# Moving the second norm's variance and Newton step from VectorE to GpSimd in a vision block with top-1 experts

### Which function is being tuned?

```python
def _layernorm(x, axis=-1, eps=1e-05):
    m = jnp.mean(x, axis=axis, keepdims=True)
    v = jnp.var(x, axis=axis, keepdims=True)
    return (x - m) / jnp.sqrt(v + eps)
...
def _L0_ffn_ref(x, W1, b1, Wg, bg, Wd, bd):          # 64 channels, 256 hidden, 8 experts
    ...
    H = jax.nn.gelu(xf @ W1 + b1, approximate=False)
    probs = jax.nn.softmax((H @ Wg + bg) / TEMP, axis=-1)
    assign = jnp.argmax(probs, axis=-1)
    out = jnp.zeros_like(xf)
    for e in range(Wd.shape[0]):
        y = H @ Wd[e] + bd[e]
        sel = (assign == e)[:, None]
        out = out + jnp.where(sel, probs[:, e:e + 1] * y, 0.0)
...
h = _L0_tok_ref(x, ...)                               # dynamic 3x3 convolution, x is (4, 64, 64, 64)
h = jnp.concatenate([cls_tok for each image, h], axis=1)
h = h + _L0_attn_ref(_layernorm(h), ...)              # state-space scan, both directions
h = h + _L0_ffn_ref(_layernorm(h), ...)               # the second norm is this one
```

### Which lines change?

VectorE now makes the negated sum of each group in one operation, and no mean. ScalarE squares 64·h − sum, which is 64 times the deviation, and sums it. GpSimd scales that by 1/64³ to the variance, raises it to the power −½ and does the Newton step, in six operations between its two trees, into two alternating `fac` tiles. VectorE only multiplies by the factor. `TPB` is 4, as `TILES` is, so the trees and their two `ms` buffers stay as they were.

```diff
-        stat = [sb(f"stat{n}", [128, 4, TPI]) for n in range(2)]
+        stat = [sb(f"stat{n}", [128, 2, TPI]) for n in range(2)]
-        fac = sb("fac", [128, 3, TPI])
+        fac = [sb(f"fac{n}", [128, 4, TPI]) for n in range(2)]
...
                 def squares(i):
-                    act.wait_ge(meaned, i + 1)
+                    act.wait_ge(summed, i + 1)
                     if i >= 2:
-                        act.wait_ge(varied, i - 1)
+                        act.wait_ge(factored, i - 1)
...
-                        last = nc.scalar.activation(sq[0:P, i % 2, t, :], hs[i % NH][0:P, t, :], ACT.Square, bias=stat[i % 2][0:P, 1, t:t + 1],
-                                                    accum_out=stat[i % 2][0:P, 2, t:t + 1])
+                        last = nc.scalar.activation(sq[0:P, i % 2, t, :], hs[i % NH][0:P, t, :], ACT.Square, scale=float(F),
+                                                    bias=stat[i % 2][0:P, 0, t:t + 1], accum_out=stat[i % 2][0:P, 1, t:t + 1])
...
-                def mean(i):
+                def minus_sum(i):
                     v.wait_ge(rested, i + 1)
...
-                    nc.vector.tensor_reduce(st[0:P, 0, 0:T], hs[i % NH][0:P, 0:T, :], AX.X, ALU.add).then_inc(sums, 1)
-                    v.wait_ge(sums, i + 1)
-                    nc.vector.tensor_scalar(st[0:P, 1, 0:T], st[0:P, 0, 0:T], -1.0 / F, None, ALU.mult).then_inc(meaned, 1)
+                    if i >= 2:
+                        v.wait_ge(squared, i - 1)
+                    nc.vector.tensor_reduce(stat[i % 2][0:P, 0, 0:T], hs[i % NH][0:P, 0:T, :], AX.X, ALU.add,
+                                            negate=True).then_inc(summed, 1)
...
-                def variance(i):
-                    v.wait_ge(squared, i + 1)
...
-                    nc.vector.tensor_scalar(st[0:P, 3, 0:T], st[0:P, 2, 0:T], 1.0 / F, LN_EPS, ALU.mult, ALU.add).then_inc(varied, 1)
...
                 def normalise(i):
                     P, T = rows(i), groups(i)
-                    v.wait_ge(powered, i + 1)
-                    nc.vector.tensor_tensor(corr, guess, guess, ALU.mult).then_inc(newton, 1)
-                    v.wait_ge(newton, 4 * i + 1)
-                    nc.vector.tensor_tensor(corr, corr, var, ALU.mult).then_inc(newton, 1)
-                    v.wait_ge(newton, 4 * i + 2)
-                    nc.vector.tensor_scalar(corr, corr, -0.5, 1.5, ALU.mult, ALU.add).then_inc(newton, 1)
-                    v.wait_ge(newton, 4 * i + 3)
-                    nc.vector.tensor_tensor(factor, guess, corr, ALU.mult).then_inc(newton, 1)
-                    v.wait_ge(newton, 4 * i + 4)
+                    v.wait_ge(factored, i + 1)
...
-                def power(i):
+                def factor(i):
...
+                    pool.wait_ge(squared, i + 1)
+                    if i >= 2:
+                        pool.wait_ge(normed, i - 1)
+                    nc.gpsimd.tensor_scalar(var, stat[i % 2][0:P, 1, 0:T], 1.0 / F ** 3, LN_EPS, ALU.mult, ALU.add).then_inc(newton, 1)
+                    pool.wait_ge(newton, 5 * i + 1)
+                    nc.gpsimd.tensor_tensor(guess, var, half[0:P, 0:T], ALU.pow).then_inc(newton, 1)
+                    pool.wait_ge(newton, 5 * i + 2)
+                    nc.gpsimd.tensor_tensor(corr, guess, guess, ALU.mult).then_inc(newton, 1)
+                    pool.wait_ge(newton, 5 * i + 3)
+                    nc.gpsimd.tensor_tensor(corr, corr, var, ALU.mult).then_inc(newton, 1)
+                    pool.wait_ge(newton, 5 * i + 4)
+                    nc.gpsimd.tensor_scalar(corr, corr, -0.5, 1.5, ALU.mult, ALU.add).then_inc(newton, 1)
+                    pool.wait_ge(newton, 5 * i + 5)
+                    nc.gpsimd.tensor_tensor(out, guess, corr, ALU.mult).then_inc(factored, 1)
...
-                    if there(i):
-                        tree(i, 0)
+                    now = batches(i) if there(i) else 0
+                    for k in range((now + 1) // 2):
+                        tree(i, k)
                     if there(i + 3):
-                        power(i + 3)
-                    if there(i) and batches(i) > 1:
-                        tree(i, 1)
+                        factor(i + 3)
+                    for k in range((now + 1) // 2, now):
+                        tree(i, k)
```

More of the change, by code:

```diff
@@ L1209, in experts @@
     TPI = 2 * TILES
+    TPB = 4
+    NB = TPI // TPB
     GATE = 11
@@ L1248, in experts @@
         gs = sb("gs", [128, 4, TPI])
[L1249 to L1252, removed]
+        ms = [sb(f"ms{n}", [128, TPB, EX * F]) for n in range(NB)]
+        s4 = sb("s4", [128, TPB, 4 * F])
+        s2 = sb("s2", [128, TPB, 2 * F])
+        s1 = sb("s1", [128, TPB, F])
         picked = [sb(f"picked{n}", [128, TPI, F]) for n in range(2)]
@@ L1257, in experts @@
         consts, filled = sem("consts"), sem("filled")
-        turned_in, rested, meaned, squared = sem("turned_in"), sem("rested"), sem("meaned"), sem("squared")
-        sums, varied, powered, newton, normed = sem("sums"), sem("varied"), sem("powered"), sem("newton"), sem("normed")
+        turned_in, rested, summed, squared = sem("turned_in"), sem("rested"), sem("summed"), sem("squared")
+        newton, factored, normed = sem("newton"), sem("factored"), sem("normed")
         turned_out, u_high, u_made = sem("turned_out"), sem("u_high"), sem("u_made")
@@ L1293, in batches @@
         def batches(i):
-            return 1 if is_cls(i) else 2
+            return 1 if is_cls(i) else NB
         with nc.Block() as block:
@@ L1477, in rest @@
                     if i >= NH:
-                        act.wait_ge(reduced, 2 * (i - NH) + 2)
+                        act.wait_ge(reduced, NB * (i - NH + 1))
                     P, n = rows(i), 128 * columns(i)
@@ L1504, in multiply @@
                     n = TPI * i + t
-                    b = 2 * i + t // TILES
+                    b = NB * i + t // TPB
                     P = rows(i)
@@ L1509, in multiply @@
                         v.wait_ge(dv, GATE * (i + 1))
-                    if t % TILES == 0 and b >= 2:
-                        v.wait_ge(halved, b - 1)
-                    nc.vector.tensor_tensor(ms[b % 2][0:P, t % TILES, :].rearrange("p (e f) -> p e f", e=EX), pE[n % 3][0:P],
+                    if t % TPB == 0 and b >= NB:
+                        v.wait_ge(halved, b - NB + 1)
+                    nc.vector.tensor_tensor(ms[b % NB][0:P, t % TPB, :].rearrange("p (e f) -> p e f", e=EX), pE[n % 3][0:P],
                                             gate[i % 2][0:P, t, :].unsqueeze(2).broadcast_to([P, EX, F]), ALU.mult).then_inc(chosen, 1)
@@ L1519, in part @@
                                             ALU.subtract).then_inc(parted, 1)
-                def mean(i):
+                def minus_sum(i):
                     v.wait_ge(rested, i + 1)
                     P, T = rows(i), groups(i)
-                    st = stat[i % 2]
-                    nc.vector.tensor_reduce(st[0:P, 0, 0:T], hs[i % NH][0:P, 0:T, :], AX.X, ALU.add).then_inc(sums, 1)
-                    v.wait_ge(sums, i + 1)
-                    nc.vector.tensor_scalar(st[0:P, 1, 0:T], st[0:P, 0, 0:T], -1.0 / F, None, ALU.mult).then_inc(meaned, 1)
+                    if i >= 2:
+                        v.wait_ge(squared, i - 1)
+                    nc.vector.tensor_reduce(stat[i % 2][0:P, 0, 0:T], hs[i % NH][0:P, 0:T, :], AX.X, ALU.add,
+                                            negate=True).then_inc(summed, 1)
                 def low(i):
@@ L1532, in low @@
                     nc.vector.tensor_tensor(u[i % 2][1][:, c], pXU[:, c], u[i % 2][0][:, c], ALU.subtract).then_inc(u_made, 1)
-                def variance(i):
-                    v.wait_ge(squared, i + 1)
-                    P, T = rows(i), groups(i)
-                    st = stat[i % 2]
-                    nc.vector.tensor_scalar(st[0:P, 3, 0:T], st[0:P, 2, 0:T], 1.0 / F, LN_EPS, ALU.mult, ALU.add).then_inc(varied, 1)
                 def normalise(i):
                     P, T = rows(i), groups(i)
-                    var = stat[i % 2][0:P, 3, 0:T]
-                    guess, corr, factor = (fac[0:P, n, 0:T] for n in range(3))
-                    v.wait_ge(powered, i + 1)
-                    nc.vector.tensor_tensor(corr, guess, guess, ALU.mult).then_inc(newton, 1)
-                    v.wait_ge(newton, 4 * i + 1)
-                    nc.vector.tensor_tensor(corr, corr, var, ALU.mult).then_inc(newton, 1)
-                    v.wait_ge(newton, 4 * i + 2)
-                    nc.vector.tensor_scalar(corr, corr, -0.5, 1.5, ALU.mult, ALU.add).then_inc(newton, 1)
-                    v.wait_ge(newton, 4 * i + 3)
-                    nc.vector.tensor_tensor(factor, guess, corr, ALU.mult).then_inc(newton, 1)
-                    v.wait_ge(newton, 4 * i + 4)
+                    v.wait_ge(factored, i + 1)
                     if i >= 1:
                         v.wait_ge(turned_out, i)
```

(21 more changed lines are left out.)

### Where does the old version spend its time?

How to read it: one execution, slowest core, us unless ns; L and a number is a source line. 1 busy time by engine, 2 the same in 40 slices (tenths; PEclk the granted TensorE clock), 3 DMA queues, 4 the chain that set the end, 5 groups by cost and what they waited for, 6 DMA issues and landing times. The chain is left out here.

```text
span 714.3 us, 9724 instructions
## 1 busy us (share of the span) xinstructions
PE 609.4 (85%) x3015; PEld 435.9 (61%) x3015; DVE 546.8 (77%) x1050; ACT 265.3 (37%) x689; POOL 385.2 (54%) x477
## 2 busy tenths in 40 slices
PE   0799899939957999999836988888988888899995
PEld 0477677736646878787623655556655555566563
DVE  7688888874976778888535888888888788888864
ACT  2222322226631222222346544555444455554310
POOL 1789999310540333333441566765676566657656
PEclk9999999988958999999956999999999999999998
DMA  6200000000000000000000000000000000000001
GB/s 239 46 1 0 0 1 1 0 0 1 0 1 0 1 0 1 0 0 1 0 0 1 2 15 16 16 15 0 16 16 16 16 16 16 16 0 16 15 16 29
DMA packets 13011, 9.75 MB, mean 14 GB/s; under 512 B 4396, under 2 KB 12716, under 8 KB 12716
## 3 DMA queue, kind: packets, MB, share of 16 engines
q1 hardware_dynamic: 12956, 9.28, 4.2%
q10 hardware_dynamic: 16, 0.00, 0.0%
HBM read 5.08 MB, written 4.20 MB: 13 GB/s over the span
## 5 line engine op out<-in xcount | busy, mean ns | idle before, releaser
L1372 PE MATMUL ex_pE<-ex_WdP,ex_hid 128*128 128x512 f32 x774 | 203.9, 406 | 0.0
L1372 PEld LDWEIGHTS ex_pE<-ex_WdP,ex_hid 128*128 128x128 f32 x774 | 139.6, 189 | 43.3 <-issue 8.1
L1673 POOL TENSOR_TENSOR ex_s<-ex_ms 128x1024 f32<-128x1024 f32 (+1 forms) x33 | 77.4, 2345 | 111.7 <-DVE ex_ms L1512 111.7
L1512 DVE TENSOR_TENSOR ex_ms<-ex_pE,ex_gate 128x512 f32<-128x512 f32 x129 | 88.4, 685 | 50.3 <-PE ex_pE L1372 49.9
L723 DVE TENSOR_TENSOR inv_prod<-inv_pW,m_img 128x504 f32<-128x504 f32 x144 | 91.6, 681 | 17.4 <-PE inv_pW L638 15.7
L1195 POOL TENSOR_TENSOR hT<-hT,ssm_gelu 128x512 f32<-128x512 f32 x32 | 47.7, 1509 | 95.8 <-ACT ssm_gelu L1168 95.8
L649 PE MATMUL inv_pS<-ident,inv_prod 128*128 128x128 f32 x576 | 87.8, 275 | 6.2 <-DVE inv_prod L723 5.5
L649 PEld LDWEIGHTS inv_pS<-ident,inv_prod 128*128 128x128 f32 x576 | 70.0, 141 | 28.7 <-DVE inv_prod L723 20.8
L638 PE MATMUL inv_pW<-inv_ysb,m_conv2L 98*128 98x512 f32 x144 | 69.4, 485 | 2.3 <-DVE inv_ysb L711 2.3
L1436 ACT ACTIVATE ex_hidf<-ex_pH,b1c 128x512 f32<-128x512 f32 (+1 forms) x68 | 45.2, 665 | 56.9 <-PE ex_pH L1325 56.9
L1341 PE MATMUL ex_pGR<-ex_hid,ex_WgP 128*32 128x512 f32 (+1 forms) x136 | 38.3, 430 | 28.8 <-DVE ex_res L1605 26.6
(11 more groups left out here) (239 smaller groups left out, 1061.9 us busy)
## 6 DMA issues: line engine op xcount, KB each, us to landing
m_img<-in_x SPq DMA_DIRECT2D x2, 2048.0 KB, 9.2
out<-ex_res SPq DMA_DIRECT2D x16, 256.0 KB, 2.3
WdT<-in_L_ffn_Wd SPq DMA_DIRECT2D x2, 256.0 KB
W1d<-in_L_ffn_W SPq DMA_DIRECT2D x2, 64.0 KB
bd<-in_L_ffn_bd SPq DMA_DIRECT2D x8, 2.0 KB
m_Bm<-in_L_attn_fwd_B_real SPq DMA_DIRECT2D x2, 16.0 KB, 2.0
m_Bm<-in_L_attn_fwd_B_imag SPq DMA_DIRECT2D x2, 16.0 KB, 2.0
m_Bm<-in_L_attn_bwd_B_real SPq DMA_DIRECT2D x2, 16.0 KB, 2.0
```

The lines of the kernel that those rows point to most:

```text
L1372: last = nc.tensor.matmul(pE[n % 3][0:P].rearrange("p e f -> p (e f)"), hid[i % 2][value][:, h, par, 128 * j:128 * j + P], WdP[weight][:, ...
L1512: nc.vector.tensor_tensor(ms[b % 2][0:P, t % TILES, :].rearrange("p (e f) -> p e f", e=EX), pE[n % 3][0:P], gate[i % 2][0:P, t, :].unsquee ...
L1673: nc.gpsimd.tensor_tensor(s4[0:P, 0:T], m[:, :, 0:4 * F], m[:, :, 4 * F:], ALU.add).then_inc(halved, 1)
```

### How long did it take before?

| | |
|---|---|
| time, median of three runs | 725.24 us |
| the three runs | 716.4, 725.36, 725.24 us |
| profiled execution: its own time | 716.47 us |
| profiled execution: span | 714.3 us |
| granted TensorE clock, mean | 0.947 |

### Faster or slower?

The kernel now needs 4.3% less time.

The kernel after takes 689.64 us (median of four runs, 688.3 to 693.8) against 721.88 us for the kernel before in the same comparison. The ratio is 0.957, with a 95% interval of 0.9484 to 0.9656: faster by 4.3%. Runs of one kernel scatter: the four of the kernel before took 716.4 to 725.4 us. The profiled execution took 688.56 us over a span of 686.5 us, at a mean granted clock of 0.946 (before: a span of 714.3 us, 0.947).

The account below looks back on a forecast made before the run. VectorE bounds an item's first half, TensorE the second; the 26.6 us of waits, less some 3 us, give 24 us off 716.4 to 725.3 us, so 692 to 701; predicted 699 us, range 688 to 712.

Parts of the forecast that it names:

- one hole: Expert stage: the next item's gate matmuls wait for VectorE's final sum (L1605), 14 times, 26.6 us in all, bounding the gain.
- it cost 4 us: VectorE's stretch before the final sum: about 4.0 us leave it with the Newton step.
- waiting behind GpSimd's tree: Two of four Newton operations on VectorE take 2.40 and 1.13 us because they stand behind GpSimd's tree operations.
- The estimate of 0.2 us for a small operation: GpSimd gets five small operations beside its power (1.65 us), each costing about 0.2 us.
- 3.2 us for the factor: On GpSimd, the factor takes 3.2 us behind a 5.4 us tree, 8.6 us in all, ready within about 10 us.
- The strongest case against: Small GpSimd operations cost about 1 us, factor late, normalisation queues behind 2.39 us; time about 722 us; no separate chance given.
- the hidden layer's parts: Parts of the hidden layer fall under GpSimd's second tree and can wait for it; some 3 us off the gain.

### Why was the prediction right, and where it was short?

**What bound the kernel.** The prediction said that TensorE needs 18.11 us of each 20.07 us item and that the rest is one hole, where the next item's gate matmuls wait for VectorE's final sum, 26.6 us over 14 items. That was right, and it is the main cause of the measured outcome: after the change the wait is gone, TensorE is busy for 18.14 of 18.21 us, and the kernel takes 689.6 us against 721.9.

**Which part of the change did it.** The prediction put it on the Newton step. With only that step moved to GpSimd, mean and variance left on VectorE, the kernel took 688.5 us, against 723.8 for the kernel before in that comparison: all of the gain. With the whole change made but the Newton step put back on VectorE it took 712.0 us, and the wait was back at 1.75 us an item.

**Why it cost 4 us.** The prediction read the 2.40 and 1.13 us of two operations on 8 elements a row as waiting behind GpSimd's tree. Right: with the step left on VectorE but set ahead of the item's last multiplication, when GpSimd has no tree to do, each of the four took 0.16 to 0.17 us and the kernel 698.7 us. So getting out of the tree's way brought 25 of the 35 us that moving the step brings in the same comparison.

The Trainium skill, "SBUF — State Buffer", section "Who interferes with whom", says that a VectorE instruction with two SBUF inputs contends with a GpSimd instruction that reads SBUF, and the one that comes second is blocked. The trace agrees for the tree: in the kernel before, the VectorE operation started 0.03 us behind the tree's first operation and took 2.40 us instead of 0.17. It does not agree for GpSimd's power, beside which VectorE's operations with two SBUF inputs kept their 0.22 to 0.23 us.

**What GpSimd would pay.** The estimate of 0.2 us for a small operation and 3.2 us for the factor held: 0.20 us each, and 513.84 to 516.89 us, 3.05 us, in the kernel after. The factor was in time by 1.28 us.

**The strongest case against.** The prediction's rival was a factor that comes after the last multiplication, so that normalisation queues behind the tree and nothing is gained. With the power done twice, the factor came 0.4 us behind the last multiplication, normalisation queued (2.88 us instead of 0.68), and the kernel took 707.1 us against 723.8. The queueing was as described, and half of the gain remained. That does not refute "nothing is gained" at the rival's own price: with five small operations of 1 us each the factor would come about 2 us late, an estimate from its own terms (5.4 + 1.65 + 5 us against 9.9 us between the fourth and the last multiplication), and no run made it that late.

**Where the sum was short.** The prediction took 3 us off the 26.6 for the hidden layer's parts, which would wait under the second tree. They did wait (841 ns each against 663), but TensorE did not wait for them. The steady item fell by 1.86 us, from 20.07 to 18.21, and all 14 waits together, of which the last two were shorter, gave back 25.0 us. So the term was worth 1.6 us and not 3: in each item TensorE still pauses for 0.07 us and is busy for some 0.03 us longer.

The larger miss is a term that the sum did not have, the low clock. In the trace of the kernel before three of eleven steady items had a granted clock of 0.92 and took 21.62 us, in a second profile four of eleven; after the change none did. That is 4.6 to 6.2 us more. Against it, 1.8 us went lost ahead of the first steady item, where ScalarE's first copy of the gate came at 397.3 instead of 395.6 us. Together 25.0 + 4.6 - 1.8 = 27.8 us, which is the difference of the two profiled spans (714.3 and 686.5 us).

**How near it came, and luck.** The forecast was 24 us off and 699 us in all. The medians are 32.2 us apart, and 689.6 us was measured, at the fast end of the range of 688 to 712. Of the 8 us between 24 and 32, the wait accounts for 1 and the low clock for about 5. The rest, a few us, is within the scatter of the runs (716.4 to 725.4 us before, 688.3 to 693.8 after): in seven profiles the expert stage's first copy started anywhere between 360.4 and 369.4 us, behind stages that no edit touched. That the time still fell inside the range owes something to the width of that range.

**What stays open.** That the low clock comes from the pause is shown only by where it stands. It stood behind the pause of 1.97 us in all seven cases, and no steady item had it where the pause was 1.75, 1.0, 0.5 or 0.07 us long. No run changed the pause alone. Why the first steady item came 1.8 us later after the change is open too.

### What carries over to other kernels?

A tiny operation with a large duration is a sign, not a cost: see whether it ends together with an operation of the other engine, and try to move it in time before moving it to another engine. Here reordering alone brought 25 of 35 us. What is moved off one engine's critical stretch needs a place on the other where it is done before it is wanted, with a known slack; here 1.65 us more than planned on an engine that is 59% busy cost 12 us in the items. Once TensorE is busy throughout an item, further relief of VectorE is worth nothing: leaving the mean and the variance on VectorE cost no time (688.5 against 689.6 us).

### What did the runs show of the hardware?

**A low clock that stands behind a short pause.** A line of gate matmuls behind the pause, and two items of the kernel before, the first of them with the low clock:

```profile
478.28 3.37 PE L1341 MATMUL ex_pGR<-ex_hid,ex_WgP 128*32 128x512 f32 x8 [1.97 <-DVE ex_res L1605]
...
core 0: us, PE busy (x) PEld busy (x) DVE busy (x) ACT busy (x) POOL busy (x), PEclk, DMA share, GB/s
473.79:495.41 21.62, 19.65 (x84) 12.63 (x83) 16.51 (x34) 9.76 (x30) 12.85 (x9) 0.92 0.04 12
495.41:515.51 20.10, 18.10 (x84) 11.95 (x83) 17.06 (x34) 9.76 (x31) 12.90 (x9) 1.00 0.05 14
```

Both did the same 84 matmuls. The first took 1.5 us more, most of it in the eight gate matmuls that follow the pause of 1.97 us, 3.37 us against 2.01. A granted clock of 1.00 is the level of 2.4 GHz; a mean of 0.92 over 21.62 us is worth about 3.5 us at 1.2 GHz, an estimate, which is about the length of those matmuls. It came behind three of eleven pauses of this length, behind four of eleven in the second profile, three or four items apart in both, and behind none of the eleven pauses of 1.75 us with the Newton step put back. Where it came, the pause and what was lost behind it took 3.5 us together. That the pause is the cause is argued from these positions, not shown.

**Which of the two starts first.** With the power done twice, GpSimd's tree started 0.08 us ahead of normalisation (511.33 and 511.41 us), and normalisation took 2.88 us instead of 0.68. In the kernel after, normalisation started 0.16 us ahead of the tree (499.88 and 500.04 us) and took its 0.68 us, and the tree took 2.78 us instead of 2.40. A lead of a tenth of a microsecond decided about 2.2 us on VectorE.

**Not every GpSimd operation blocks.** While GpSimd worked on its power, 1.65 us on 8 elements a row, VectorE's operations with two SBUF inputs ran at 0.22 to 0.23 us, in the kernel after as in the one before. With GpSimd idle, an operation of the same shape took 0.22 us. From the kernel after, then from the kernel before, the last line with GpSimd idle:

```profile
514.12 1.65 POOL L1652 TENSOR_TENSOR ex_fac<-ex_fac,ex_half 128x8 f32<-128x8 f32 x1
...
514.43 0.23 DVE L1563 TENSOR_TENSOR ex_gl<-ex_gl,ex_gs 128x64 f32<-128x64 f32 x1
...
525.23 0.23 DVE L1570 TENSOR_TENSOR ex_gl<-ex_gl,ex_gs 128x64 f32<-128x64 f32 x1
...
528.05 0.22 DVE L1596 TENSOR_TENSOR ex_gate<-ex_gl,ex_gs 128x64 f32<-128x64 f32 x1
```

The tree of 1024 elements a row held VectorE up for its whole 2.40 us; the power held up nothing, though it is longer than the tree's second operation (1.30 us), beside which an operation of 0.17 us took 1.13. What blocks is not told by the duration alone.
